# Expert tiles in pairs: two up products, two down products of the pair in front, then the transposes

## The diff under test

ORDER becomes two halves of the same form: two up products, two down products of the pair in front (for tiles 2 and 3 those of the group before), then the four transposes. The last two down products come behind the last group. The flags that tell which sends must wait are packed with an offset of two tiles to fit, and TensorE unpacks two weight addresses of the group before at each entry of a run of groups.

```diff
-        ORDER = [("up", 0), ("rows", 0), ("up", 1), ("hidden", 0), ("rows", 1), ("up", 2), ("hidden", 1), ("down", 0),
-                 ("up", 3), ("rows", 2), ("hidden", 2), ("down", 1), ("hidden", 3), ("rows", 3), ("down", 2), ("down", 3)]
+        ORDER = [("up", 0), ("up", 1), ("down", 2), ("down", 3), ("rows", 0), ("rows", 1), ("hidden", 0), ("hidden", 1),
+                 ("up", 2), ("up", 3), ("down", 0), ("down", 1), ("rows", 2), ("rows", 3), ("hidden", 2), ("hidden", 3)]
+
+        def group_of(g, what, j):
+
+            if what == "down" and j >= GROUP // 2:
+                g = g - 1
+            return g if not isinstance(g, int) or g >= 0 else None
...
             def up(g, j, at):
 
                 b = j % 2
-                if j == 0:
-
-                    pe.wait_ge(*tile_done(xt_lo_done, g, GROUP - 1))
+                pe.wait_ge(*tile_done(xt_lo_done, g, j))
...
-                    elif what == "down":
-                        down_rows(g, j, at[j])
+                    elif what == "down" and group_of(g, what, j) is not None:
+                        down_rows(group_of(g, what, j), j, at[j])
                 return follow
+
             def run(g, half, n):
 
+                at = {}
+                if not isinstance(g, int) or g:
+                    was = experts_of(g - 1)
+                    for j in range(GROUP // 2, GROUP):
+                        at[j] = weights_at(was, j)
                 experts = experts_of(g)
                 for i in range(n):
-                    experts = group(g + i, i % 2, half + i // 2, experts, AHEAD if i < n - 1 else None)
+                    experts = group(g + i, i % 2, half + i // 2, experts, at, AHEAD if i < n - 1 else None)
+                return at
             run(0, 0, PEEL)
             with pe.Fori(0, (GROUPS - 2 * PEEL) // RUNS) as t:
                 run(t * RUNS + PEEL, t * (RUNS // 2) + PEEL // 2, RUNS)
-            run(GROUPS - PEEL, (GROUPS - PEEL) // 2, PEEL)
+            at = run(GROUPS - PEEL, (GROUPS - PEEL) // 2, PEEL)
+            for j in range(GROUP // 2, GROUP):
+                down_rows(GROUPS - 1, j, at[j])
...
+            def take_result(g, j):
+                act.wait_ge(*tile_done(y_full, g, j))
+                if not isinstance(g, int) or g:
+
+                    act.wait_ge(sent[j], 16 * g)
+                nc.scalar.copy(ysb[:, j, :], scr[:, j % 2, 0:D]).then_inc(y_done[j], 1)
...
                 free = tile_done(sent, g, j, SUMS)
                 if differ is not None:
                     back = g if j >= SUMS else g - 1
-                    free = (free[0], (differ // 2 ** j) % 2 + back)
+                    free = (free[0], (differ // 2 ** ((j + GROUP // 2) % GROUP)) % 2 + back)
...
                 for what, j in ORDER:
-                    if what == "down":
-                        send(g, odd * GROUP + j, j, differ)
+                    if what == "down" and group_of(g, what, j) is not None:
+                        send(group_of(g, what, j), (odd if j < GROUP // 2 else 1 - odd) * GROUP + j, j, differ)
...
             groups(pool, group)
+            for j in range(GROUP // 2, GROUP):
+                send(GROUPS - 1, GROUP + j, j, None)
```

More of the change, by code:

```diff
@@ L235, in build @@
         packed = sb("packed", [1, GROUPS], F32, moe)
-        other = sb("other", [1, LISTS], F32, moe)
+        other = sb("other", [1, LISTS + GROUP // 2], F32, moe)
         others = sb("others", [1, GROUPS], mybir.dt.int32, moe)
@@ L615, in turn_rows @@
                 pe.wait_ge(got[at], (half + 1) * 16)
-                if j >= 2:
-                    pe.wait_ge(*tile_done(xt_lo_done, g, j, 2))
+                free = tile_done(xt_lo_done, g, j, 2)
+                if free:
+                    pe.wait_ge(*free)
                 for k in range(KD):
@@ L662, in experts_of, with weights_at, group @@
                 return pe.value_load(whose[0:1, bass.ds(g, 1)], min_val=0, max_val=E ** GROUP - 1)
-            def group(g, odd, half, experts, ahead=None):
-                at, follow = {}, None
+            def weights_at(experts, j):
+                return (experts // E ** j) % E * EW
+            def group(g, odd, half, experts, at, ahead=None):
+                follow = None
                 for n, (what, j) in enumerate(ORDER):
@@ L670, in group @@
                     if what == "up":
-                        at[j] = (experts // E ** j) % E * EW
+                        at[j] = weights_at(experts, j)
                         up(g, j, at[j])
@@ L852, in group @@
                         nc.scalar.copy(ht_hi[0:EH, b, :], ring[0:EH, 2, b, 0:D]).then_inc(ht_hi_done[j], 1)
[L853 to L858, removed]
+                    elif what == "down" and group_of(g, what, j) is not None:
+                        take_result(group_of(g, what, j), j)
             groups(act, group)
+            for j in range(GROUP // 2, GROUP):
+                take_result(GROUPS - 1, j)
             for i in range(JOIN):
@@ L1060, in lists_experts @@
                 flat = of_list[:, 0, :, :].rearrange("o h p -> o (h p)")
-                note(V.memset(other[:, 0:2], 1.0))
-                note(V.tensor_tensor(other[:, 2:LISTS], flat[:, 2:LISTS], flat[:, 0:LISTS - 2], ALU.not_equal))
-                note(V.scalar_tensor_tensor(other[:, :], flat[:, 0:LISTS], float(E), other[:, :], ALU.is_ge, ALU.max))
+                note(V.memset(other[:, 0:4], 1.0))
+                note(V.tensor_tensor(other[:, 4:LISTS + 2], flat[:, 2:LISTS], flat[:, 0:LISTS - 2], ALU.not_equal))
+                note(V.scalar_tensor_tensor(other[:, 2:LISTS + 2], flat[:, 0:LISTS], float(E), other[:, 2:LISTS + 2], ALU.is_ge, ALU.max))
                 note(V.tensor_scalar(flat, flat, float(E - 1), None, ALU.min))
@@ L1068, in lists_experts @@
                 note(V.scalar_tensor_tensor(whose[:, :], packed[:, :], float(E), of4[:, :, 0], ALU.mult, ALU.add))
-                by4 = other[:, :].rearrange("o (g j) -> o g j", j=GROUP)
+                by4 = other[:, 0:LISTS].rearrange("o (g j) -> o g j", j=GROUP)
                 note(V.scalar_tensor_tensor(packed[:, :], by4[:, :, 3], 2.0, by4[:, :, 2], ALU.mult, ALU.add))
```

## The program it belongs to

```
E, K, I, H = 16, 4, 176, 256
topk_w, topk_idx = top_k(softmax(x @ gate_w.T), K)      # 4 of 16 experts for each token
topk_w = topk_w / topk_w.sum(-1)
combine = (one_hot(topk_idx, E) * topk_w[..., None]).sum(1)
def step(acc, ew):
    w_gu, w_d, cw = ew
    gu = x @ w_gu.T
    h = silu(gu[:, :I]) * gu[:, I:]
    return acc + h @ w_d.T * cw[:, None]
out = x + shared + scan(step, over the 16 experts)
```

## The kernel as it stood

| what | value |
|---|---|
| median of 3 runs | 1114.1 us (1113.87 to 1121.95) |
| profiled execution, its own time | 1119.61 us |
| span of its profile | 1117.5 us |
| TensorE busy, whole span | 940.1 us (84%) |
| GpSimd busy, whole span | 609.6 us (55%) |
| 840 to 940 us: TensorE, VectorE, ScalarE, GpSimd busy | 98.05, 49.51, 54.25, 67.22 us |
| 840 to 940 us: granted TensorE clock, DMA share | 1.00, 0.71 |

### Profiler output for the unedited kernel

One profiled execution on the slowest core, in us unless ns is written; L12 is line 12 of the kernel. 1 busy time (PEld: TensorE's weight loads), 2 busy tenths in 40 slices (PEclk: granted clock), 3 DMA queues, 4 the chain that ended last, 5 costly groups with the idle time before them and its releaser, 6 DMA issues.

```text
span 1117.5 us, 20788 instructions
## 1 busy us (share of the span) xinstructions
PE 940.1 (84%) x5544; PEld 815.5 (73%) x5545; DVE 680.4 (61%) x1621; ACT 484.3 (43%) x1023; POOL 609.6 (55%) x480
## 2 busy tenths in 40 slices
PE   3189989989989989989989977459999999999940
PEld 3068868778877777877876865448989989989930
DVE  4764965965956956956857747844545545445423
ACT  3445434435335336326326313445555555555520
POOL 4043338548448448358457462816666666667640
PEclk9599989989989989989989997869999999999975
DMA  7200002102102102102101124857777777767769
GB/s 296 81 1 20 10 30 85 46 10 84 56 5 79 56 11 75 55 18 85 38 26 59 38 86 149 263 166 121 124 121 120 121 119 122 126 113 127 116 125 369
DMA packets 73297, 104.82 MB, mean 94 GB/s; under 512 B 8336, under 2 KB 61712, under 8 KB 72752
## 3 DMA queue, kind: packets, MB, share of 16 engines
q0 software_dynamic: 26928, 37.90, 18.7%
q1 hardware_dynamic: 45184, 62.31, 17.8%
q10 hardware_dynamic: 1152, 4.19, 0.9%
HBM read 49.05 MB, written 55.31 MB: 93 GB/s over the span
## 4 chain that ended last, share of the span: by engine, by line
PE 33%; issue 28%; POOL 23%; DVE 7%; DMA 5%; ACT 2%; SPq 1%; POOLq 0%; DVEq 0%; ACTq 0%
PE ring L470 20%; POOL hid_lo L1297 9%; PE scr L470 9%; POOL listed L1352 8%; POOL res L1345 4%; DMA part<-sum_b 2%; PE ring L640 2%; PE ring L620 2%; DMA eraw<-w_down 1%; DMA sum_b<-ysb,put_now 1%; DVE eh L1239 1%; DVE xt_lo L1217 1%; DVE ht_lo L1247 1%; ACT eg L844 1%; DVE wlo L1013 1%
## 5 line engine op out<-in xcount | busy, mean ns | idle before, releaser
L1297 POOL TENSOR_TENSOR hid_lo<-hid,hid_hi 128x512 fp32r<-128x512 f32 x112 | 160.2, 1438 | 205.2 <-ACT hid_hi L712 204.8
L1364 POOL DMA_INDIRECT sum_a<-ysb,put_now x72 | 111.8, 1552 | 88.2 <-DMA sum_a<-ysb,put_now 49.7
L1239 DVE SCALAR_TENSOR_TENSOR eh<-eg,xg,ring 128x176 f32<-128x176 f32 x144 | 57.3, 398 | 157.0 <-ACT eg L844 156.9
L470 PE MATMUL ring<-y_hi,whi 128*128 128x512 f32 x256 | 108.9, 425 | 50.5 <-DVE hid L936 25.8
L1352 POOL DMA_INDIRECT listed<-xrow,slot_u x128 | 129.9, 1015 | 37.1 <-issue 37.1
L1364 POOL DMA_INDIRECT sum_b<-ysb,put_now x72 | 111.7, 1552 | 39.8 <-DMA sum_b<-ysb,put_now 19.4
L470 PE MATMUL ring<-feat_hi,whi 128*128 128x512 f32 x288 | 117.5, 408 | 17.3 <-DVE hid L936 14.8
L470 PE MATMUL ring<-whi,hid_hi 128*128 128x256 f32 x448 | 127.6, 285 | 1.4 <-POOL hid_lo L1297 1.4
L470 PE MATMUL ring<-wlo,hid_hi 128*128 128x256 f32 x448 | 126.7, 283 | 0.0
L470 PE MATMUL ring<-whi,hid_lo 128*128 128x256 f32 x448 | 126.7, 283 | 0.0
L719 ACT ACTIVATE gate<-ring 128x512 f32<-128x512 f32 x112 | 66.2, 597 | 125.4 <-PE ring L470 125.4
(11 more groups left out here) (203 smaller groups left out, 2384.3 us busy)
## 6 DMA issues: line engine op xcount, KB each, us to landing
xg<-listed SPq DMA_DIRECT2D x144, 144.0 KB, 2.9
eraw<-w_up SPq DMA_DIRECT2D x16, 352.0 KB, 6.9
xin<-x SPq DMA_DIRECT2D x8, 512.0 KB, 3.5
sum_b<-padrow SPq DMA_DIRECT2D x8, 512.0 KB, 3.8
sum_a<-x SPq DMA_DIRECT2D x8, 512.0 KB, 3.0
part<-sum_a SPq DMA_DIRECT2D x8, 512.0 KB, 12.2
part<-sum_b SPq DMA_DIRECT2D x8, 512.0 KB, 13.8
out<-part ACTq DMA_DIRECT2D x8, 512.0 KB, 6.9
```

The costliest lines, as they stand in the source:

```text
L470: mm = pe.matmul(out, lhs[a], rhs[b], start=first and n == 0, stop=last and n == 2)
L1239: V.scalar_tensor_tensor(eh[:, b, :], eg[:, b, :], xg[:, odd * GROUP + j, bass.ds(expert + WCOL, 1)], ring[:, 1, b, EI:2 * EI], ALU.mult, ...
L1297: G.tensor_tensor(hid_lo[:, f, :], hid[:, silu.events[turn.kind].index(event) % 2, :], hid_hi[:, f, :].bitcast(F32), ALU.subtract).then_in ...
L1364: G.indirect_dma_start(out=sums[j % SUMS], out_offset=bass.IndirectOffsetOnAxis(ap=put_now[:, at:at + 1], axis=0), in_=ysb[:, j, :], in_of ...
```

## A guess before measuring

TensorE was taken to pace the expert stage. Saving 0.5 us over some 34 groups, 17 to 18 us, less 2.5 us at entries and 1.5 us at the end, gives about 14 us less: 1100 us, range 1093 to 1110.

## Measured

Faster: a run takes 1.1% less time than it did.

| | before | changed |
|---|---|---|
| median, first comparison | 1113.98 us (1113.59 to 1121.95) | 1104.45 us (1098.01 to 1106.28) |
| ratio, 95% interval | | 0.9888 (0.984 to 0.9936) |
| profiled execution, its own time | 1119.61 us | 1106.28 us |
| span of its profile | 1117.5 us | 1104.1 us |
| TensorE busy, 840 to 940 us | 98.05 us | 99.06 us |

Executions of either kernel differ by 8 to 9 us among themselves; the medians of four say 9.5 us and the two profiled executions 13.3 us.

A forecast was written before the change was run, and what follows sets the result against it.

The forecast's parts named there:

- a saving of about 14 us: Expert stage: 17 to 18 us gained over some 34 groups, less 2.5 us at loop entries and 1.5 us at the end.
- The mechanism: Expert stage: other products between transposes and the products needing them keep TensorE from waiting, saving 0.5 us a group.
- a wait of 0.33 us a group: Before the down products of tiles 2 and 3, TensorE stands still for the turned hidden tile's lower part, 0.33 us.
- 0.1 us lost at each of five passages from transposes to products: In each old group, TensorE loses a further 0.1 us at each of five passages from transposes to products.
- The forecast of 8.5 us a group: Changed group without waits: four up products, four down products, eight transpose pairs and two passages, 8.5 us against 9.02.
- 3.4 us of work between each stretch and the products that need it: Behind each transpose stretch, two up and two older down products, about 3.4 us, outlast the cast, subtraction, Silu and product.
- What was to be given back: Five loop entries each read a second word and unpack two more weight addresses, 0.5 us each; the end adds 1.5 us.
- The longer end: After the last group's start, two more sends wait for the send two before, so the end comes some 1.5 us later.
- The rival, sends that pace the stage: Expert stage: send pairs at 4.5 to 4.6 us hold groups at 9.1 us, about 1120 us; chance of slower 0.10.

## Review

### Why the prediction was right, and where its sum was off

The prediction was 1100 us, between 1093 and 1110, from a saving of about 14 us; the medians gave 1104.45 against 1113.98 us, a ratio of 0.9888 (0.984 to 0.9936). The mechanism was right. That the number came so near is in part luck: in the changed stage the saving was nearer 16 us, and the base it was taken from, 1114 us, lay about 5 us under the kernel's median in a longer comparison (1118.86 us), so two errors offset each other in part.

**The main cause.** TensorE no longer waits for the casts and subtractions behind its transposes, because the products of another pair now stand between a transposed tile and the product that needs it. In the old order the down products of tiles 2 and 3 began 0.55 us after the last pair of transposes, where 0.13 us is the time such a pair takes when nothing is waited for; in the new one no product there waits, and a group takes 8.51 us where the loop's groups took about 9.02. That one wait, 0.42 us, is most of the difference; more of the same stood ahead of tile 0's down product in some groups, as at 913.42, where 0.40 us passed instead of 0.13. With this distance taken away and the transposes left in one stretch the kernel took 1202.9 us in one execution, with TensorE waiting twice in every half group. With the distance kept and the transposes spread again it took 1099.68 us, and a turn of eight groups 69.32 us, as with the change. So the pair in front carries the gain, and the stretch of transposes none of it.

**The wait was read rightly, but not its size.** The prediction named a wait of 0.33 us a group, ahead of tile 2's down product, and put the rest down to passages (the places where TensorE goes from transposes to a product). The wait was 0.55 - 0.13 = 0.42 us, and it was one end of a chain for two tiles: with only tile 2's hidden transposes moved ahead, its wait shrank to under 0.1 us, tile 3's product waited instead, and a turn of eight groups took 73.62 us (73.24 before). There tile 3's first product came 1.44 us after the start of its transposes, no sooner; with no wait for tile 2 the old order has only about 1.15 us of work in that place (two pairs of transposes, 0.22 and 0.13 us, and a down product, 0.80 us). Of the orders tried, only those with more work in between helped.

**A step that failed: 0.1 us lost at each of five passages from transposes to products.** A passage costs nothing that can be measured: with eight passages in a group instead of two a turn took 69.32 us against 69.46. The product behind a pair of transposes starts 0.13 us after them and its successor 0.25 us later, 0.38 us in all; a pair inside a stretch takes 0.22 us and the next product 0.16, the same 0.38. The gap in the row of the first product was visible, the shorter slot of the transposes ahead of it was overlooked. The forecast of 8.5 us a group came out because its sum leaves this price out: four up products at 0.96, four down products at 0.71 and eight pairs of transposes at 0.22 are 8.44 us, and two passages at 0.1 us would have made it 8.64, some 5 us more over 34 groups. That slip met the measured 8.51 us.

**A step that was said too broadly: 3.4 us of work between each stretch and the products that need it.** That holds for the turned rows. Behind the turned hidden tiles stand only the two up products: turned from 905.36 on, their lower parts ended at 907.21 and the down products began at 907.74. Where the old order made TensorE wait, its product came 0.14 us after the lower part, so about 0.4 us is spare: enough, but not wide.

**What was to be given back.** At the entries of TensorE's loop and of the last two groups, 2.5 us were expected, 0.5 us for each of five more words read and unpacked. The chain of waits shows stops of 0.61, 1.38, 0.94, 1.38 and 0.60 us, 0.98 on average, where the kernel before stops for 0.79, 0.81, 0.81, 0.80 and 0.43 us, 0.73 on average: 0.25 us more at each, 1.3 us in all. The estimate, which rested on no row, was twice too high. The longer end was sized well: from the first product of the last two groups to the last send 24.13 us against 22.33, 1.8 us more where 1.5 was expected; the sends there follow each other at 4.4 to 4.6 us a pair, as forecast.

**The saving itself is nearer 16 us than 14.** From the first transposes of the expert stage to the end the traces have 381.4 and 380.5 us before, and 365.4 and 364.8 us after. In the first pair the four turns of the loop give 14.4 us, the two groups ahead of it 4.0 us, and the end takes 1.8 + 0.6 us back. The gain ahead of the loop was not forecast as such: two down products, 1.44 us of work, have moved from there to behind the last group, where the sends last longer anyway, and two groups at the loop's gain make 1.0 us; the remaining 1.5 us was not traced. In a longer comparison on one chip the ratio was 0.9836 (0.9803 to 0.9869), 1102.05 against 1118.86 us. That the first medians showed only 9.5 us fits a start of the expert stage that lay anywhere between 730.8 and 738.7 us in the traces, but the executions behind those medians were not traced.

**The rival, sends that pace the stage, did not come about.** Three sends in a row to the first sum followed each other at 4.24 and 4.18 us with the new half group, each of them released by its result from ScalarE. Other sends in the loop did wait for a landing (36 to the second sum, 18.2 us together), but TensorE, which sets the pace, shows only one wait there besides its entries, of 0.43 us. Only in the last two groups, where every send waits for the one two before, did landings set the pace.

### What to carry to other kernels

Measure how long the other engines need from a tile's first transpose to the product that uses it (through a cast, a subtraction and their queues; here 1.44 us in one place and 1.85 us in another, from 911.57 to 913.42, where more stood ahead in the queues), and put at least that much independent work between the two, for all tiles of a group at once: moving one tile's work only handed the wait to the next. Price an order by the time from one whole step to the next of the same kind; a longer gap at a single row may be paid for by a shorter one beside it. Where executions of unchanged code differ by half the gain or more, as here, compare the length of the changed stage in two traces of each kernel.

### What the runs showed of the hardware

Part of what the dense stage differs by from execution to execution goes with TensorE's granted clock. Of 13 executions of the kernel before, the shortest (1113.90 us) had a mean granted clock of 0.937 and the longest (1122.96 us) 0.928. In the first trace of that kernel, after a wait of 3.51 us, the same products start 0.43 us apart instead of 0.23, at a granted clock of 0.50 from 406 to 411 us, the lower of the two levels, 1.2 GHz:

```profile
401.77 0.39 PE L470 MATMUL ring<-y_lo,whi 128*128 128x512 f32 x1
402.00 0.39 PE L470 MATMUL ring<-y_hi,wlo 128*128 128x512 f32 x1
405.90 0.79 PE L470 MATMUL ring<-y_hi,whi 128*128 128x512 f32 x1 [3.51 <-DVE hid L936]
406.49 0.63 PE L470 MATMUL ring<-y_lo,whi 128*128 128x512 f32 x1
406.92 0.63 PE L470 MATMUL ring<-y_hi,wlo 128*128 128x512 f32 x1
```

The same 80 us of the dense stage, of the kernel before and then of the changed kernel with its transposes spread among the products again (us, busy time and count of TensorE, its weight loads, VectorE, ScalarE and GpSimd, then granted clock, DMA share, GB/s):

```profile
320.00:400.00 80.00, 73.75 (x397) 61.77 (x396) 55.62 (x117) 33.84 (x51) 46.48 (x39) 0.96 0.14 49
```

```profile
320.00:400.00 80.00, 73.02 (x404) 61.44 (x404) 58.05 (x124) 34.13 (x51) 47.16 (x39) 1.00 0.14 49
```

The code there is the same, and the second never fell to the lower level in this stretch: seven more matmuls lie in it, and its expert stage began at 730.83 us instead of 736.14. The Trainium skill, page "TensorE: Matmul & The Clock Gate", section "Part 1: The HAM clock gate (the "warmup" mystery)", says that the same kernel shows different numbers of slow matmuls at its start from run to run. These two traces of the same dense code agree in the middle of a kernel, with a clock of 0.96 and 1.00 over the 80 us. The clock is not all of it: from 80 to 660 us the second traces of both kernels had 0.97, and their expert stages began at 734.63 us (before) and 737.45 us (changed).

Stretches of 0.80 us of transposes twice a group did not lower the clock here: the granted clock was 1.00 from 840 to 940 us in the changed kernel.
